# A transformer block on one core: preparation, self- and cross-attention joined into one pipeline of 16 items

## What was changed

`prepare` and the two calls of `attention` are replaced by one function, `decoder`. It runs 16 items (8 self, then 8 cross) through one pipeline of the same order of steps and pairs; the batch of item n is n modulo 8. The rows stay in one SBUF tile from the load of x until feed-forward, which reads them there; the split context stays in SBUF too. Norming x, splitting the context and splitting the weights are spread over the pipeline's steps, and the table of the memory is computed in step 1. `ps_t` has two buffers of two banks each; to make room, values, turned maxima and turned outputs share one bank (`ps_far`), and rows, projections and table share another (`ps_near`), each with a fixed order of use. The bias of the values is added to the rows by GpSimd, which adds the residual also; ScalarE copies the values. The weights of the last stages (19 pieces of up to 512 columns) are converted during the expert stage: GpSimd adds two loaded pieces, ScalarE scales and rounds, GpSimd subtracts.

```diff
-def prepare(nc, c, x, normed, ctx_t, ctx_hl, wkv, table, matrices, shared, shared_hl):
+def decoder(nc, c, x, ctx_t, wkv, layers, others, rows, ctx_hl, ctx_dram, table):
...
+        LAYERS = len(layers)
+        ITEMS = LAYERS * BATCHES
+        LEAD, TAIL = 2, 2
+        STEPS = range(-LEAD, ITEMS + TAIL)
...
+        near, far = {}, {}
+        for t in STEPS:
+            nxt, new, old = t + 1, t + 2, t - 1
+            for p in range(PAIRS):
+                for kind, n, at in ((TURN, new, 0), (QUERY, new, 1), (KEY, new, 2), (VALUE, nxt, 5)):
+                    if p == at and within(n):
+                        near[kind, n] = len(near)
+                if t == TABLE_AT and p == 6:
+                    near[TABLE, 0] = len(near)
+                for kind, k, n, at in ((PV, 3, old, 0), (TOP, 1, t, 1), (OUT, 0, old, 2), (PV, 0, t, 3), (TOP, 0, nxt, 4),
+                                       (PV, 1, t, 5), (OUT, 1, old, 6), (PV, 2, t, 7)):
+                    if p == at and within(n):
+                        far[kind, k, n] = len(far)
...
+        ps_t = ring(ps, "ps_t", [P, 2, BANK])
+        ps_s = ring(ps, "ps_s", [P, TT, SEQ])
+        ps_near = ps("ps_near", [P, 2, SEQ])
+        ps_far = ps("ps_far", [P, BANK])
+        ps_rows = ps_near[:, :, :].rearrange("p t (n w) -> p (t n) w", w=2 * HD)
+        ps_tops = ps_far[0:HALF, 0:SEQ]
+        ps_outs = ps_far[:, :].rearrange("p (h e) -> p h e", e=VW)
...
+                def memory_rows():
+                    pe.wait_ge(near_emptied, near[TABLE, 0])
+                    pe.wait_ge(w_kv_loaded, 16)
+                    for b in range(BATCHES):
+                        pe.wait_ge(ctx_loaded[b], 16)
+                    for k in range(NT):
+                        for dc in range(DC):
+                            mm = nc.tensor.matmul(ps_rows[:, k, :], ctx_raw[:, dc, k * P:(k + 1) * P], w_kv[:, dc, :],
+                                                  start=(dc == 0), stop=(dc == DC - 1))
+                    mm.then_inc(near_filled, 1)
...
+                def shifted_scores(n, p):
+                    if p % (PAIRS // 2) == 0:
+                        pe.wait_ge(m_loaded[2 * p // PAIRS][n % 2], 16 * (n // 2 + 1))
+                    if PAIRS * n + p >= 2:
+                        pe.wait_ge(exps_done, PAIRS * n + p - 1)
+                    for j in range(2):
+                        h = 2 * p + j
...
+                for t in STEPS:
+                    nxt, new, old = t + 1, t + 2, t - 1
+                    for p in range(PAIRS):
+                        if within(t):
+                            shifted_scores(t, p)
+                        if within(nxt):
+                            scores(nxt, 2 * p)
+                        if p == 0 and within(old):
+                            values(old, GROUPS - 1)
+                        if p == 1 and within(t):
+                            turn_maxima(t, 1)
+                        if p in (2, 6) and within(old):
+                            turn_outputs(old, (p - 2) // 4)
+                        if p in (3, 5, 7) and within(t):
+                            values(t, (p - 3) // 2)
+                        if p == 4 and within(nxt):
+                            turn_maxima(nxt, 0)
+                        if p == 0 and within(new):
+                            turn_rows(new)
+                        if p == 1 and within(new):
+                            project(QUERY, new, 0)
+                        if within(nxt):
+                            scores(nxt, 2 * p + 1)
+                        if p == 2 and within(new):
+                            project(KEY, new, 1)
+                        if p == 5 and within(nxt):
+                            project_values(nxt)
+                        if p == 6 and t == TABLE_AT:
+                            memory_rows()
...
+                def exponentials(n, p):
+                    act.wait_ge(t_filled, PAIRS * n + p + 1)
+                    if p >= 4:
+                        act.wait_ge(far_filled, far[PV, (p - 4) // 2, n] + 1)
+                    elif n > 0:
+                        act.wait_ge(far_filled, far[PV, (p + 4) // 2, n - 1] + 1)
+                    w = width(n)
+                    nc.scalar.activation(probs[p % 4][:, :, 0:w], ps_t[p % 2][:, :, 0:w], ACT.Exp, scale=SCALE).then_inc(exps_done, 1)
...
+                def copy_outputs(n, gr):
+                    act.wait_ge(far_filled, far[PV, gr, n] + 1)
+                    nc.scalar.copy(o_t[n % 2][:, gr, :], ps_far[:, 0:SEQ]).then_inc(far_emptied, 1)
...
+                def copy_values(n):
+                    act.wait_ge(near_filled, near[VALUE, n] + 1)
+                    if n >= 2:
+                        act.wait_ge(far_filled, far[PV, GROUPS - 1, n - 2] + 1)
+                    nc.scalar.activation(v[n % 2][:, :, :, 0:HD], ps_near[:, :, :].rearrange("p t (h e) -> p t h e", e=HD), ACT.Copy,
+                                         scale=1 / LIFT).then_inc(near_emptied, 1)
...
+                row_stats(0)
+                first_low(0)
+                row_norm(0)
+                first_low(1)
+                row_stats(1)
+                nc.vector.memset(kv_rows[:, :, :], 0.0).then_inc(cleared, 1)
...
+                def add_bias(n):
+                    pool.wait_ge(near_filled, near[TURN, n] + 1)
+                    to = rows[:, n % BATCHES, :, :]
+                    nc.gpsimd.tensor_tensor(to, to, bv[n // BATCHES][:, :].unsqueeze(1).to_broadcast([P, TT, D]), ALU.add).then_inc(biased, 1)
+
+                def add_residual(n):
+                    pool.wait_ge(far_emptied, far[OUT, 1, n] + 1)
+                    pool.wait_ge(biased, n + 1)
+                    nc.gpsimd.tensor_tensor(total[n % 2][:, :, :], att[n % 2][:, :, :, :].rearrange("p t h e -> p t (h e)"),
+                                            rows[:, n % BATCHES, :, :], ALU.add).then_inc(summed, 1)
...
-                        sp.dma_start(x2_in[new.slot][:, :, :], x2[new.n]).then_inc(x2_loaded[new.slot], 16)
+                    old, older = t.plus(-2), t.plus(-4)
...
+        STAGES = 3
+        pieces = [(srcs, hl, at, min(2 * D, hl.shape[2] - at)) for srcs, hl in matrices for at in range(0, hl.shape[2], 2 * D)]
+        raw = [ring(sb, f"raw{k}", [P, 2 * D], n=STAGES) for k in range(2)]
+        raw_loaded = ring(sem, "raw_loaded", n=STAGES)
+        raw_summed, lifted, piece_hi, piece_split = (sem(n) for n in ("raw_summed", "lifted", "piece_hi", "piece_split"))
...
+                    n = t.n - 1
+                    if 0 <= n < len(pieces):
+                        srcs, hl, at, w = pieces[n]
+                        r = raw[0][n % STAGES][:, 0:w]
+                        act.wait_ge(raw_summed, n + 1)
+                        nc.scalar.activation(r, r, ACT.Copy, scale=LIFT / 2).then_inc(lifted, 1)
+                        act.wait_ge(lifted, n + 1)
+                        nc.scalar.copy(hl[:, HI, at:at + w], r).then_inc(piece_hi, 1)
...
+                        if f == 1 and 0 <= t.n - 2 < len(pieces):
+                            n = t.n - 2
+                            w = pieces[n][3]
+                            pool.wait_ge(raw_loaded[n % STAGES], 32 * (n // STAGES + 1))
+                            nc.gpsimd.tensor_tensor(raw[0][n % STAGES][:, 0:w], raw[0][n % STAGES][:, 0:w], raw[1][n % STAGES][:, 0:w],
+                                                    ALU.add).then_inc(raw_summed, 1)
+                        if f == 4 and 0 <= t.n - 3 < len(pieces):
+                            n = t.n - 3
+                            _, hl, at, w = pieces[n]
+                            pool.wait_ge(piece_hi, n + 1)
+                            nc.gpsimd.tensor_tensor(hl[:, LO, at:at + w], raw[0][n % STAGES][:, 0:w], hl[:, HI, at:at + w],
+                                                    ALU.subtract).then_inc(piece_split, 1)
...
-        attention(nc, c, "self", True, h0, [projections[n] for n in ("wq1", "wk1", "wv1")], x1, None,
-                  i["L0_xattn_bv1"], i["L0_xattn_g1"], i["L0_xattn_be1"])
-        x2 = dram("x2", rows)
-        attention(nc, c, "cross", False, x1, [projections[n] for n in ("wq2", "wk2", "wv2")], x2, ctx_hl,
-                  i["L0_xattn_bv2"], i["L0_xattn_g2"], i["L0_xattn_be2"])
...
+        with ExitStack() as held:
+            resident = held.enter_context(nc.sbuf_tensor("resident", [P, BATCHES, TT, D], F32))
+            context = held.enter_context(nc.sbuf_tensor("context", [P, 2, DC, TOKENS], F16))
+            w1_hl, w2_hl = parts(held, "w1_hl", [width]), parts(held, "w2_hl", [D], width)
+            layers = [Layer([(i[f"w{w}{n}"], parts(held, f"w{w}{n}_hl", [D])) for w in "qkv"],
+                            i[f"L0_xattn_bv{n}"], i[f"L0_xattn_g{n}"], i[f"L0_xattn_be{n}"]) for n in "12"]
+            decoder(nc, c, i["x"], i["ctx_t"], i["mem_wkv"], layers, [(i["mem_wq"], mem_wq), (i["w1"], w1_hl), (i["w2"], w2_hl)],
+                    resident, context, ctx_hl, table)
```

(123 more changed lines are left out.)

472 lines of the change are left out of this document (374 added, 98 removed).

## What the kernel has to compute

```python
def _mha(q_in, k_in, v_in, Wq, Wk, Wv, bv, causal):      # 16 heads of 16 features
    q = jnp.einsum('bsd,hde->bhse', q_in, Wq)
    k = jnp.einsum('btd,hde->bhte', k_in, Wk)
    v = jnp.einsum('btd,hde->bhte', v_in, Wv) + bv[None, :, None, :]
    scores = jnp.einsum('bhse,bhte->bhst', q, k) * HEAD ** (-0.5)
    if causal:
        scores = jnp.where(mask, scores, -jnp.inf)
    p = jax.nn.softmax(scores, axis=-1)
    o = jnp.einsum('bhst,bhte->bhse', p, v)
    return o.transpose(0, 2, 1, 3).reshape(B, S, H * E)

# input_tensor is the layer norm of x, encoder_output is the context
sa = _mha(x, x, x, Wq1, Wk1, Wv1, bv1, causal=True)
x = _layernorm(sa + input_tensor, g1, be1)
ca = _mha(x, encoder_output, encoder_output, Wq2, Wk2, Wv2, bv2, causal=False)
x = _layernorm(x + ca, g2, be2)
ffn = jax.nn.relu(x @ Wf1 + bf1) @ Wf2 + bf2
x = _layernorm(x + ffn, g3, be3)
```

## Where the time went without the edit

| | us |
|---|---|
| median of 3 runs | 1650.26 |
| lowest and highest | 1638.63, 1658.85 |
| the profiled execution's own time | 1641.78 |
| its span | 1640.0 |
| busy: TensorE | 1221.0 |
| busy: VectorE | 1002.6 |
| busy: ScalarE | 592.2 |
| busy: GpSimd | 348.8 |
| TensorE busy in 122 to 250 us (self, steady) | 111.87 of 128 |
| TensorE busy in 340 to 470 us (cross, steady) | 118.59 of 130 |
| of these 128 us, TensorE waited for ScalarE's exponential | 3.3 |
| of these 130 us, the same | 4.1 |

### Profiler output for the unedited kernel

The page is one execution under the profiler, slowest core; times in us unless marked ns, Lnnn a source line. Parts: engine busy times, 40 slices in busy tenths (PEclk is TensorE's granted clock), DMA queues, the critical chain, the costliest instruction groups (busy, mean ns, idle before and its releaser), DMA issues. The chain is left out here.

```text
span 1640.0 us, 26017 instructions
## 1 busy us (share of the span) xinstructions
PE 1221.0 (74%) x9362; PEld 809.1 (49%) x9362; DVE 1002.6 (61%) x2708; ACT 592.2 (36%) x1145; POOL 348.8 (21%) x521
## 2 busy tenths in 40 slices
PE   3168887389884988305999999993069998599998
PEld 3035553255541776204777777773035554245454
DVE  4747665367772443405888888884446664377776
ACT  4115444045551642004565655651015555000000
POOL 2203335001112235461121211214510100010100
PEclk9989777589995998557999999997558988699999
DMA  9333231333312124327566565633512211101000
GB/s 349 110 90 98 78 90 37 90 104 92 116 60 54 55 85 142 119 92 270 187 216 211 194 236 193 213 116 110 186 48 63 76 44 38 52 27 33 27 13 14
DMA packets 128406, 181.56 MB, mean 111 GB/s; under 512 B 14083, under 2 KB 98838, under 8 KB 124310
## 3 DMA queue, kind: packets, MB, share of 16 engines
q1 hardware_dynamic: 121702, 159.92, 29.7%
q0 software_dynamic: 3584, 8.92, 1.8%
q10 hardware_dynamic: 2992, 11.06, 1.7%
HBM read 131.42 MB, written 48.23 MB: 110 GB/s over the span
## 5 line engine op out<-in xcount | busy, mean ns | idle before, releaser
L1427 PE MATMUL moe_ps_u<-moe_x_hl,moe_up_hl 128*128 128x256 f16 x1932 | 226.5, 276 | 39.7 <-DVE moe_up_hl L1495 31.6
L1427 PEld LDWEIGHTS moe_ps_u<-moe_x_hl,moe_up_hl 128*128 128x128 f16 x1932 | 184.6, 99 | 81.7 <-DVE moe_up_hl L1495 38.0
L1770 PE MATMUL mix_ps_e<-wr_hl,mix_u_hl 128*128 128x512 f16 x768 | 173.5, 382 | 0.0
L1495 DVE SCALAR_TENSOR_TENSOR moe_up_hl<-moe_up_in,moe_up_hl 128x512 f16<-128x512 f32 x161 | 103.9, 679 | 54.5 <-ACT moe_up_hl L1476 54.5
L1539 POOL CAST moe_mid_hl<-moe_mid 128x256 f16<-128x256 f32 x161 | 68.4, 425 | 314.4 <-DVE moe_mid L1510 314.4
L1882 DVE SCALAR_TENSOR_TENSOR mix_acc<-mix_ps_e,mix_shares,mix_acc 128x256 f32<-128x256 f32 x256 | 110.4, 477 | 40.2 <-PE mix_ps_e L1770 39.8
L1476 ACT ACTIVATE moe_up_hl<-moe_up_in 128x512 f16<-128x512 f32 x161 | 99.2, 619 | 62.1 <-DMA moe_up_in<-in_moe_w 62.1
L1770 PEld LDWEIGHTS mix_ps_e<-wr_hl,mix_u_hl 128*128 128x128 f16 x768 | 75.1, 98 | 84.2 <-issue 2.5
L752 DVE TENSOR_REDUCE memory_neg_m<-memory_ps_s 128x2 f32<-128x512 f32 x128 | 84.3, 689 | 48.9 <-PE memory_ps_s L529 46.4
L1439 PE MATMUL moe_ps_y<-moe_down_hl,moe_mid_hl 128*128 128x256 f16 x966 | 109.0, 273 | 0.0
L752 DVE TENSOR_REDUCE cross_neg_m<-cross_ps_s 128x2 f32<-128x512 f32 x128 | 83.5, 687 | 39.1 <-PE cross_ps_s L529 35.9
(11 more groups left out here) (311 smaller groups left out, 2207.2 us busy)
## 6 DMA issues: line engine op xcount, KB each, us to landing
moe_up_in<-in_moe_w SPq DMA_DIRECT2D x23, 1792.0 KB, 7.5
moe_down_in<-in_moe_w SPq DMA_DIRECT2D x23, 896.0 KB, 4.6
xs<-zeros SPq DMA_DIRECT2D x8, 736.0 KB
moe_x_in<-xs SPq DMA_DIRECT2D x23, 256.0 KB, 4.5
ys<-moe_y SPq DMA_DIRECT2D x23, 256.0 KB, 7.9
prep_raw<-in_mix_wr ACTq DMA_DIRECT2D x4, 1024.0 KB, 22.2
self_q_st<-self_q_dram SPq DMA_DIRECT2D x48, 64.0 KB, 2.6
self_k_st<-self_k_dram SPq DMA_DIRECT2D x48, 64.0 KB, 2.6
```

Of the source, the lines that this page charges most:

```text
L1427: mm = nc.tensor.matmul(bank[:, m, :], up_hl[t.slot][:, w, m, dc, f * P:(f + 1) * P], x_hl[t.slot][:, x, dc, :], start=(dc == 0 and w == x ...
L1495: nc.vector.scalar_tensor_tensor(up_hl[t.slot][:, LO, :, :, at].rearrange("p m c h -> p (m c) h"), up_in[t.slot][:, :, :, at].rearrange("p ...
L1770: mm = nc.tensor.matmul(ps_e[fill % RING][:, :, :], u_hl[t.slot][:, r, dc, k * P:(k + 1) * P], wr_hl[:, m, dc, 2 * q:2 * q + 2, :], start= ...
```

## A guess before measuring

TensorE was taken to set the pace once a pipeline runs and mostly to wait outside; -55 + 7 - 52 - 4 - 8 + 14 + 10 = -88 us turns 1650 into 1562 us, range 1530 to 1602.

## Measured

Run time went down by 5.5%.

| | before | after |
|---|---|---|
| median, us | 1645.36 (4 runs) | 1555.92 (4 runs) |
| lowest and highest | 1638.63, 1658.85 | 1549.49, 1561.23 |
| ratio | | 0.9445, 95% interval 0.9369 to 0.9521 |
| profiled execution's own time, its span | 1641.78, 1640.0 | 1561.23, 1559.5 |
| busy: TensorE, VectorE | 1221.0, 1002.6 | 1208.1, 988.3 |

The kernel became 89 us faster by the medians. The two profiled executions lie 80.5 us apart, and the difference can be laid out without a gap between marks on TensorE that both have. The mark inside an item is the turning of its second eight maxima, in its second pair of heads; it is there once per item.

The account below looks back on a forecast made before the run.

Parts of the forecast that it names:

- Start: Before self-attention's first transpose: 71.85 us becomes about 17, 55 us less; row statistics and weight halves in the filling give back about 7.
- Handover: From eighth self item to first cross item: 73.8 us becomes one pitch of 21.7 us, 52 us less.
- End of the items: Ahead of feed-forward: without the store and load of the rows, 4 us less.
- Steady items: Attention items: TensorE's waits for the shifted-score bank and two small VectorE operations per item, 8 us less in all.
- Table: The memory table's 64 f32 products, hidden in the preparation before, now in TensorE's queue inside the pipeline: 14 us more.
- Expert stage: Expert stage converts 19 weight pieces; GpSimd's f32 work slows VectorE about 0.5 us on each of 19 tiles: 10 us more.
- The rival: GpSimd holds VectorE up 2.5 us on 16 items and 23 tiles: 98 us, time 1650; within 2% had chance 0.05.

## Afterwards

### Why the prediction was right, and where its parts were wrong

The change made the kernel 89 us faster, 1645.36 to 1555.92 us; forecast was 1562 us, in a range of 1530 to 1602. The main cause is that TensorE no longer stands idle at the two places where a stage used to start from nothing: the start (54.6 us less before the first transpose) and the handover from self- to cross-attention (47.8 us less between corresponding points). For the handover a run shows it: cutting only the pipeline in two again, with everything else kept, took 37 us back by the medians and 32 us in the profile. For the start it is read from the two traces; no run put the preparation back ahead of the pipeline. The direction and the places of the gain were forecast rightly, but that the time came within 6 us is luck: the expert stage cost 20.9 us more than forecast, and feed-forward, for which the forecast had nothing, took 21.5 us less. The two profiled executions lie 80.5 us apart; in them the memory attention, whose code is the same, took 13.9 us more after the change, at a lower clock.

- **Start, 55 us less, 7 given back.** The 55 are right: 71.85 to 17.28 us. TensorE had stood idle there for 16.92 us and again for 41.07 us, around the table's 13.86 us. The 7 us for statistics and weight halves in the filling were not there: from the first transpose to the first item's mark it took 42.44 us before and 42.40 after. VectorE was busy 17 of 40 us in the filling before and 26 of 38 after, so it had room.
- **Handover, 52 us less.** Right in mechanism, 47.8 measured. The size was off by a row read wrongly: the forecast took 263.40 us for the start of the eighth item's shifted scores, and these are the seventh pair of the item before. The eighth item begins at 266.38, which makes the distance 70.8 us, the pitch 22.1, and the gain 48.7. With the pipeline cut in two, and the rows still in SBUF, the stretch between the two marks took 64.5 us, where the joined one took 24.4 and the kernel before 72.2. So 40 us of the 47.8 are the refilling; the other 7.7 us go with what else differs there, above all the rows' way through DRAM, and are less than the 17.3 us that TensorE waited for rows before the change. No run separates them.
- **End of the items, 4 us less.** The forecast took these 4 us off for the rows that no longer pass through DRAM. The stretch became 5.5 us shorter, but only 1.5 of them lie between the last matmul of the items and feed-forward (19.2 us before, 17.8 after), where TensorE now waits for a load of feed-forward's parameters. Putting back store and load of the rows made this gap 2.5 us longer. The other 4.0 us are the draining of the last item, 21.6 to 17.6 us, and they are the second buffer's: with one buffer of shifted scores it took 21.3 us. So the near hit is in part luck.
- **Steady items, 8 us less.** The self and cross items together took 4.8 us more after the change; without the 11.4 us of the table in them that is 6.7 us less, nearly all in the self items. The reason given, TensorE's waits for the exponential, holds only in part. With one buffer of shifted scores and all else as after, ten items at full pace took 211.19 us, with two 210.96: the waits had only moved. But the third to the sixth item took 6.3 us more, at a granted clock of 0.76 and not 0.89, and the self items as a whole 4.2 us more (164.4 and 160.2).
- **Table, 14 us more.** 11.4, one block between two pieces of the second self item. The direction and place are right.
- **Expert stage, 10 us more: this is the term that was mis-sized.** It cost 30.9 us, 338.89 to 369.75. The forecast had the mechanism and a case of it from the trace before, but set 0.5 us per tile with nothing measured for that size, where 19 pieces with two GpSimd passes each, nearly all of 1.33 to 1.44 us, meet a VectorE that is busy 83 of 100 us. VectorE's busy time rose by 30.8 us over 38 passes, 0.8 us each, and the stage by 30.9. Without those passes, but with all loads and ScalarE work kept, it took 338.88 us. VectorE's low parts read two tiles in SBUF: by the Trainium skill, page "SBUF — State Buffer", section "SBUF: two separate sides", of such an operation and one of GpSimd that reads SBUF, the one that starts first blocks the other for its whole instruction. The trace agrees: an operation of 0.68 us that began during a pass took 1.75 us and ended 0.54 us after it. In all, 37 operations with two tiles in SBUF began during a pass, 19 of 0.68 us and 18 of 0.41 us; they took 1.70 and 1.04 us on average, 30.7 us more in all. The 19 that began during a pass but read PSUM and one tile of SBUF kept their 0.41 us. A third group with two tiles in SBUF kept its 583 ns too; the 38 of them that overlapped with a pass had all begun before it.
- **Feed-forward, not in the forecast: 21.5 us less.** The step that failed is the 4 us taken off for rows that no longer pass through DRAM. It looked only at the beginning of the stage. Inside it TensorE had waited 8.4 us for later rows, and more went with these waits: other waits, and matmuls at a lower clock (117.4 us busy at 0.85 before, 108.9 at 0.90 after). With the rows stored and loaded through DRAM again the stage took 144.55 us; in five profiles without it took 122.6 to 125.2.
- **The rival**, that GpSimd holds VectorE up by 2.5 us in each of 16 items and 23 tiles, had the right agent. It came true by half in the expert stage (30.9 us over 23 tiles is 1.3 each) and not at all in the items: the maxima, VectorE's largest work there, read PSUM and in the cross items kept 685 ns (687 before), and VectorE's busy time fell in the self items (102.9 to 100.1 us) and in the cross items (107.0 to 101.2). So it lies with what VectorE reads, not with how busy GpSimd is; GpSimd was busy 82 of 160 us among the self items.

### What to carry to other kernels

Where a pipeline is filled and drained at each stage, look for TensorE's idle time between corresponding points of two stages, and take off one pitch: that difference is about the gain of joining them (48.7 us by this rule here, 47.8 measured), and nothing at full pace has to improve for it. Before work goes to GpSimd, look at what VectorE reads beside it: here a VectorE operation on two SBUF tiles paid for each GpSimd pass during which it began, and with VectorE busy four fifths of the time the stage grew by all of it; one that read PSUM and one SBUF tile paid nothing. Don't price a second buffer by the waits that the trace shows for the first: at full pace it gave 0.2 us over ten items, as the waits moved elsewhere, and most of its 9.9 us lay in the draining and in early items that ran at a higher clock with it.

### What the runs showed of the hardware that was not expected

The memory attention is the same code with the same 1360 matmuls in all six kernels, and its length follows the granted clock, from profile to profile, over a range of 17 us (first to last matmul):

| profile of | us | granted clock |
|---|---|---|
| one buffer of shifted scores | 208.3 | 0.80 |
| before | 210.9 | 0.79 |
| changed, second profile | 220.9 | 0.75 |
| without GpSimd's passes over weights | 221.1 | 0.75 |
| feed-forward with rows from DRAM | 223.0 | 0.73 |
| two pipelines of eight items | 223.6 | 0.73 |
| changed, first profile | 224.9 | 0.71 |

The two profiles of the changed kernel alone differ by 4 us here, of 6.1 us between their spans, with the same program. So a comparison of two profiles has to set such a stretch aside. The kernel before has one profile only, so it stays open whether its 210.9 us are the same spread or whether the change made this stretch longer. What fixes the clock there was not found.

Part of what a gap costs came back behind it: after the seam between two pipelines, a stretch at 0.58, the cross items were granted 0.99 and took 8.2 us less than in the one pipeline, which had 0.93 there. This is one profile; whether the gap was the reason is not shown. Fewer gaps did not bring a higher clock either: the whole span had 0.857 before the change and 0.854 after.
